# Ordering and writing the neighbour lists of a graph network between the neighbours' sum and the second product of its first convolution

**Profile.** The page is one execution under the profiler, slowest core; times in us unless marked ns, Lnnn a source line. Parts: engine busy times, 40 slices in busy tenths (PEclk is TensorE's granted clock), DMA queues, the critical chain, the costliest instruction groups (busy, mean ns, idle before and its releaser), DMA issues.

```text
span 1708.1 us, 20637 instructions
## 1 busy us (share of the span) xinstructions
PE 1038.7 (61%) x6130; PEld 679.8 (40%) x6146; DVE 1255.3 (73%) x3552; ACT 683.2 (40%) x1119; POOL 1080.1 (63%) x1057
## 2 busy tenths in 40 slices
PE   0030274676826876476946687477837786668777
PEld 0020142553416443453426343363426443544373
DVE  7988676985969776996869856996869653844472
ACT  1020042544624453435525444344525453534543
POOL 3777777756777477765777477774777477760000
PEclk9999987788968888688968788688868888788889
DMA  5263431316213442325312262314412151112000
GB/s 185 95 202 95 112 120 50 89 46 212 83 52 83 131 156 58 87 51 170 124 50 83 88 200 57 88 44 155 145 50 59 47 172 46 49 47 87 0 1 13
DMA packets 95587, 157.26 MB, mean 92 GB/s; under 512 B 20342, under 2 KB 62332, under 8 KB 95372
## 3 DMA queue, kind: packets, MB, share of 16 engines
q1 hardware_dynamic: 62060, 88.62, 15.5%
q0 software_dynamic: 33312, 66.45, 15.1%
HBM read 142.41 MB, written 12.58 MB: 91 GB/s over the span
## 4 chain that ended last, share of the span: by engine, by line
POOL 31%; DVE 29%; issue 17%; PE 13%; ACT 5%; DMA 3%; POOLq 1%; DVEq 0%; ACTq 0%; SPq 0%
POOL gath L424 30%; PE psA L1232 5%; DVE score L940 4%; DVE found L843 2%; DVE stats L744 2%; DVE top L841 2%; DVE best L909 2%; DMA gath<-h_rows,order 2%; DVE tmp L920 2%; PE psA L1300 2%; ACT hn L588 1%; DVE found L826 1%; PE psC L1379 1%; DVE hcT L920 1%; PE psB L1197 1%
## 5 line engine op out<-in xcount | busy, mean ns | idle before, releaser
L424 POOL DMA_INDIRECT gath<-h_rows,order x913 | 943.6, 1033 | 365.9 <-issue 275.4
L909 DVE TENSOR_REDUCE best<-gath 128x128 f32<-128x3200 f32 (+7 forms) x64 | 208.2, 3261 | 185.9 <-DMA gath<-h_rows,order 184.3
L1197 PE MATMUL psB<-ident,hn 128*128 128x128 f32 x192 | 53.3, 434 | 310.5 <-ACT hn L588 287.7
L549 ACT ACTIVATE prob<-score,negmax 128x1024 f32<-128x1024 f32 x128 | 147.1, 1149 | 140.7 <-DVE negmax L940 83.9
L588 ACT ACTIVATE hn<-xs,shift,root 128x128 f32<-128x128 f32 x168 | 66.9, 480 | 300.2 <-DVE shift L757 300.2
L1232 PE MATMUL psA<-mask,score 128*128 128x512 bf16 x752 | 167.5, 383 | 1.5 <-issue 0.7
L1197 PEld LDWEIGHTS psB<-ident,hn 128*128 128x128 f32 x192 | 34.4, 217 | 324.6 <-ACT hn L588 300.3
L1347 PE MATMUL psB<-prob,gz 128*128 128x512 f32 x256 | 127.4, 627 | 21.8 <-ACT gz L559 21.8
L1300 PE MATMUL psA<-gn,probT 128*128 128x128 f32 x1024 | 133.0, 288 | 0.0
L1300 PEld LDWEIGHTS psA<-gn,probT 128*128 128x128 f32 x1024 | 127.6, 204 | 0.8
L1232 PEld LDWEIGHTS psA<-mask,score 128*128 128x128 bf16 x768 | 76.5, 100 | 102.5 <-issue 15.5
(11 more groups left out here) (179 smaller groups left out, 2282.8 us busy)
## 6 DMA issues: line engine op xcount, KB each, us to landing
raw<-in_adj_dram SPq DMA_DIRECT2D x64, 512.0 KB, 3.9
kraw<-in_adj_dram SPq DMA_DIRECT2D x64, 512.0 KB, 5.7
gath<-h_rows,order POOLq DMA_INDIRECT x977, 2.5
h<-in_x_dram SPq DMA_DIRECT2D x8, 512.0 KB, 8.4
h_rows<-h SPq DMA_DIRECT2D x8, 512.0 KB, 3.6
xs<-in_x_dram SPq DMA_DIRECT2D x8, 512.0 KB, 4.6
hn<-agg_rows SPq DMA_DIRECT2D x8, 512.0 KB, 7.6
out_dram<-xs SPq DMA_DIRECT2D x8, 512.0 KB, 3.5
```

The source lines that it names most:

```text
L424: return nc.gpsimd.indirect_dma_start(out=dst[0:parts], out_offset=None, in_=h0_rows[q][:, :], in_offset=bass.IndirectOffsetOnAxis(ap=orde ...
L549: nc.scalar.activation(prob[:, t % 2, :], score[:, t % 2, :], ACT.Exp, bias=negmax[:, t:t + 1], scale=-1.0, accum_out=total[:, t:t + 1]).t ...
L909: V.tensor_reduce(out=best[:, t, :], in_=rows.rearrange("p (s c) -> p c s", c=C), axis=AX_X, op=ALU.max).then_inc(reduced, 1)
L1197: last = nc.tensor.transpose(dst[:, t * P:(t + 1) * P], src[:, t * P:(t + 1) * P], ident[:, :])
```

**Timings so far.**

- median of 3 runs: 1703.1 us (1701.65 to 1708.33)
- profiled execution, its own time: 1710.71 us
- span of the profile: 1708.1 us
- busy: VectorE: 1255.3 us (73%)
- busy: GpSimd: 1080.1 us (63%)
- busy: TensorE products: 1038.7 us (61%)
- busy: ScalarE: 683.2 us (40%)
- chain that ended last: GpSimd 31%, VectorE 29%, issue 17%, TensorE 13%
- its largest line: GpSimd's gather, L424, 30%

**Reference program.**

```python
h = relu(layernorm(x)); x = x + sage_max(adj, h)      # for each node the maximum over its first 25 neighbours
h = relu(layernorm(x)); x = x + attention1(h, adj)    # softmax over axis 1, elu behind it
h = relu(layernorm(x)); x = x + attention2(h, adj)    # softmax over the last axis
h = relu(layernorm(x)); x = x + two_convs(h, adj)     # below

# sage_max
vals, idx = top_k(where(A != 0, -arange(N), -inf), 25)
agg = where(valid, X[idx], -inf).max(axis=2)          # 0 joins where degree <= 25
out = relu(concat([X, agg]) @ W + b)

# two_convs, twice: root product, and neighbours' sum divided by the degree
agg = einsum('bij,bid->bjd', mask, x) / deg
x = elu(x @ w_root + b + agg @ w_rel)
```

**Patch.** TensorE issues `sort_lists` behind the last neighbours' products of the first convolution, ahead of the two products that wait for the division; before, it came behind them. It waits for `ideg_sb` first, since `psC`, into which it writes, holds the turned reciprocal degrees until ScalarE has copied them. VectorE calls `list_nodes` behind `divide(g, 0)`, ahead of the rest of the selection for tile 0, the elu and `split(g, 1)`; before, it came behind `split(g, 1)`.

```diff
                 divide(g, 0)
+                if left >= 2:
+                    list_nodes(g + 2, q)
                 if left >= 3:
                     select(g + 3, o, (0,), range(7, PASSES))
                 elu(g, 0)
                 if left >= 3:
                     select(g + 3, o, (1, 2), range(0, 5))
                 split(g, 1)
-                if left >= 2:
-                    list_nodes(g + 2, q)
                 if left >= 3:
                     select(g + 3, o, (1, 2), range(5, PASSES))
                 divide(g, 1)
...
                 for h in range(2):
                     neighbours(h, 2, range(T)).then_inc(neigh_ps, 1)
+                if lists is not None:
+
+                    pe.wait_ge(ideg_sb, g + 1)
+                    sort_lists(*lists)
                 for h in range(2):
                     pe.wait_ge(neighT_sb, 4 * g + 2 * n + h + 1)
                     nc.tensor.matmul(psD[:, COLS[h]], conv_w[:, 2 * n + 1, :], aggT[:, COLS[h]], start=False, stop=True).then_inc(conv_ps, 1)
-                if lists is not None:
-                    sort_lists(*lists)
```

**Estimate beforehand.** The prediction took GpSimd's row of gathers, which waits for VectorE's lists, to bound the kernel. Five iterations at 10.7 us plus 6.5 us for the last gave 60 us off 1703.1, so 1643 us, within 1632 to 1662.

**Outcome.** Faster: a run takes 3.4% less time than it did.

The kernel with the change takes 1648.89 us, median of 4 runs (1643.75 to 1651.56); the kernel before took 1705.71 us beside it. The ratio is 0.9664, 95% interval 0.9626 to 0.9701: faster, by about 57 us. The forecast was 1643 us within 1632 to 1662.

The account below looks back on a forecast made before the run.

Parts of the forecast that it names:

- The bound: From a graph's lists to the third tile's reduction: GpSimd's gathers set the pace, having idled 15.45 us until VectorE wrote the lists.
- A wait of 14.63 - (10.7 - 5.7) = 9.6 us: VectorE's wait for the third tile's gathered rows: 14.63 us before, roughly 9.6 us forecast, so the gathers still end last.
- The size of one step: Lists of one iteration: ordering ends near 379.2, write near 379.6 in place of 390.29, 10.7 us sooner.
- the sixth: Last iteration that writes lists, no selection between: GpSimd idles 12.65 us there, about 6.5 us of gain counted.
- the sum of 60 us: Whole forecast gain over six iterations: 5 x 10.7 + 6.5 = 60 us off 1703.1.
- The cost: Convolution's products wait about 1 us for the ordering, VectorE stalls some 1.5 us at the write; 7.16 us to spare.
- VectorE's own gain up to the third tile: VectorE's way to the third tile's reduction: 5.7 us sooner, entering the forecast of its remaining wait there.
- The way to the other side: Earlier gathers slowed by VectorE's work or waiting for something else: only the convolution's delay left, 1712 us; no separate chance given.

**Why the prediction was right.**

The main cause is the earlier start of GpSimd's gathers. In six iterations GpSimd idled until VectorE had written the next graph's lists; the change took these waits from 89.5 to 30.3 us, 59.2 us less, and the kernel became 56.8 us faster (1705.7 to 1648.9 us). With everything of the change in place but GpSimd held until the old moment, the kernel took 1709.7 us and the gain was gone. Whether the earlier start would have been enough with the second convolution held back as before, no run shows; but from the first gather to the third tile's reduction it took 90.3 to 91.7 us in all six kernels, with the second convolution early or late.

**The bound, right.** The prediction held that the gathers, not VectorE's own work, set the pace from the lists to the third tile's reduction. With the change the third tile is still waited for, 9.72 us in the first iteration. Its reduction came 9.87 us sooner, about as much as the first gather (9.71 us). A wait of 14.63 - (10.7 - 5.7) = 9.6 us had been worked out, the gathers 10.7 us sooner and VectorE 5.7 us. That it came so close is luck: the gathers' rows came 9.9 and VectorE 4.9 us sooner, both 0.8 us less, and the two errors cancel.

**The size of one step, a little too large.** 10.7 us an iteration had been counted, and 9.7 us came in the first. The end of the neighbours' sum had been read off the start of a division at 377.31 us, taken for the second. It was the first half's; a line of the same timeline before shows the second, which waits for TensorE:

```profile
377.31 0.68 DVE L998 TENSOR_TENSOR aggT<-psA,probT 128x512 f32<-128x512 f32 x1
378.50 0.69 DVE L998 TENSOR_TENSOR aggT<-psA,probT 128x512 f32<-128x512 f32 x1 [0.52 <-PE psA L1232]
```

So the sum ended near 378.3, the ordering ran from 378.42 and the write began at 380.21, not at 379.2. The later iterations gained a little more than the first, for a reason that is not shown. These are the first gathers of the fifth iteration, before and after:

```profile
1169.90 0.98 POOL L424 DMA_INDIRECT gath<-h_rows,order  x1 [15.29 <-DVE order L899]
...
1118.94 0.98 POOL L424 DMA_INDIRECT gath<-h_rows,order  x1 [4.91 <-DVE order L899]
```

After five iterations the gathers start 51.0 us sooner, 10.2 us for each in the mean, and the sixth, for which 6.5 us had been counted, adds 7.0 us (57.9 us in all). So the sum of 60 us was 5 x 0.5 us too large in the one term and 0.5 us too small in the other.

**The cost, right as to the end, wrong on the way.** About 1 us of delay had been counted for the convolution's products and 1.5 us for VectorE's stall at the write, both falling into slack. The products came 1.7 us later (380.02 in place of 378.30) and the stall was 0.90 us, but the second convolution came earlier, its root products at 385.89 in place of 390.34, since TensorE's wait for the written lists ahead of it had ended as well. The prediction had missed that. By itself it brings nothing: the kernel before with only that wait moved out of the way took 1704.3 us, ratio 0.9999 to before, and VectorE waited 19.7 us more for gathered rows. The delay showed its price where the lists could not profit: with the ordering early but the write late the kernel took 1711.6 us, 5.3 us more than before.

**VectorE's own gain up to the third tile, near by luck.** The prediction had taken the 7.16 us of waiting at the first tile, less 1.5 us of stall, and so had VectorE 5.7 us sooner at the third. The first tile's reduction came 426.94 - 417.38 = 9.6 us sooner, since the second convolution was earlier too. About half of that was lost again behind it: VectorE then waited 2.93 us for TensorE at the attention's first score, and shorter at other places. The second tile's reduction, at 457.75 us after, stood here before:

```profile
462.65 5.63 DVE L909 TENSOR_REDUCE best<-gath 128x128 f32<-128x3200 f32 x1
```

It came only 4.9 us sooner. This costs nothing, as the wait for the third tile absorbs it.

**The way to the other side, not taken.** Earlier gathers might have been slowed by VectorE's work beside them. One gather took 1033 ns in the mean before and after, and all of them 943.6 and 942.9 us.

The Trainium skill, page "TensorE: Matmul & The Clock Gate", section "The mechanism", says that products start and end strictly in the order of the program. The traces agree: in the kernel where the write alone was moved, the ordering stood behind the two products and began at 381.45 us, as they ended, and VectorE waited 3.03 us for it at the write; with the whole change it stood ahead of them, began at 378.42 us, and the wait was 0.90 us.

**What to carry to other kernels.**

Where an engine idles for an index list or a token that another one has long been able to write, look at what stands ahead of that write in the program of the writer: here it was a selection, an elu and a split that had nothing to do with it, and going ahead of them brought 57 us of 1706. For the whole gain both links have to move, the products that feed the write and the write itself: the write alone brought 43.5 us, the products alone lost 5.3. Read when an input is complete off the last instruction that waits for it, and not off the first of a pair; and if two waits end at the moved instruction, put each back or take it away alone to see which counts.

**What the runs showed of the hardware.**

A gather that runs beside VectorE's large bf16 mask write is held up. Two lines of the timeline before:

```profile
417.46 2.32 DVE L1032 TENSOR_SCALAR mask<-kinds 128x8192 bf16<-128x8192 bf16 x1
...
417.97 2.62 POOL L424 DMA_INDIRECT gath<-h_rows,order  x1 [0.30 <-issue]
```

And the gather beside the same write in GpSimd's timeline after:

```profile
415.65 2.62 POOL L424 DMA_INDIRECT gath<-h_rows,order  x1 [0.30 <-issue]
```

Its neighbours took 0.94 us, this one 2.62 us, in both kernels; after, the mask write ran from 415.14 us for 2.32 us. Both ended 0.8 us behind the mask write. The change moved the mask write and the gathers together, so the toll stayed the same. The Trainium skill, page "SBUF — State Buffer", section "Who interferes with whom", says that VectorE in a two-port mode contends with GpSimd for the port pair that the two share: whichever issues first has it for the whole instruction, and the other blocks. These rows, in which the mask write began 0.5 us ahead of the gather, agree with that, though no row shows the mode and no run here took the mask write away. Another pair of the timeline before does not fit the order of issue:

```profile
345.30 2.92 POOL L424 DMA_INDIRECT gath<-h_rows,order  x1 [0.30 <-issue]
...
345.79 2.28 DVE L1066 TENSOR_SCALAR mask<-kinds 128x8192 bf16<-128x8192 bf16 x1
```

Here the gather began first, by 0.5 us, and was held up to 2.92 us all the same, while the mask write took its usual 2.28 us.
